# The last batch's softmax division moved to VectorE, and the end of attention reordered

### What does this kernel compute?

```python
def attention(h, Wqkv, bqkv, Wproj, bproj):
    B, L, _ = h.shape                                   # 4, 1024, 512
    qkv = (h @ Wqkv + bqkv).reshape(B, L, 3, H, HD)     # H = 16, HD = 32
    q, k, v = jnp.moveaxis(qkv, 2, 0)
    attn = jnp.einsum('blhd,bmhd->bhlm', q, k) * HD ** (-0.5)
    attn = jax.nn.softmax(attn, axis=-1)
    out = jnp.einsum('bhlm,bmhd->blhd', attn, v).reshape(B, L, D)
    return out @ Wproj + bproj
...
x = x + gate_msa * attention(h)
```

### What does the change do?

For the last batch (`divided`) the product of value sums and reciprocals is issued by VectorE right behind the sum and the reciprocal, and no longer by GpSimd. At the end, the transposes of the first 512 rows stand ahead of the last step's value product and go to the four `work` tiles, where they had gone to the two `s_exp` tiles behind it; the transposes of the second 512 rows stand behind two of the first four projections, and VectorE's split and gated products follow the same order.

```diff
--- before.py
+++ after.py
@@ -278,6 +278,10 @@
         n, i = divmod(8 * h + r + 8 + SM_AHEAD, 8)
         return (n, i) if n < H or not last else None
 
+    def divided(b):
+
+        return b == NB - 1
+
     def v_places(half, j, lo_part):
 
         d = slice(0, HD) if lo_part else slice(HD, 2 * HD)
@@ -670,22 +674,30 @@
             pe.wait_ge(k_rows, NST)
             for b in range(NB):
                 window(b)
-            for r in range(8 - LAG, 8):
-                use_pair(NB - 1, H - 1, r)
-
-            for u in range(NT):
+            def tail_rows(u, places):
+
                 pe.wait_ge(o_ready, NB * 2 * H - 1 + u)
                 for fc in range(KC):
-                    if u or fc >= 2:
-                        pe.wait_ge(r_lo, R_END + KC * u + fc - 1)
-                    transpose_chunk(s_exp[fc % 2][:], lambda g: o_rows[:, TG * u + g, :], fc).then_inc(tp_full, 1)
-                pe.wait_ge(r_lo, R_END + KC * (u + 1))
-                for g in range(TG):
-                    if u:
-                        pe.wait_ge(wk_free, g + 1)
-                    if u == 0 and g == 0:
-                        pe.wait_ge(gate_in, NB * 32)
-                    projection(work(g), TG * u + g, range(KC)).then_inc(wk_full, 1)
+                    if fc >= len(places):
+                        pe.wait_ge(r_lo, R_END + KC * u + fc - len(places) + 1)
+                    transpose_chunk(places[fc % len(places)], lambda g: o_rows[:, TG * u + g, :], fc).then_inc(tp_full, 1)
+
+            def tail_projection(n):
+                if n >= TG:
+                    pe.wait_ge(wk_free, n - TG + 1)
+                pe.wait_ge(r_lo, R_END + KC * (n // TG + 1))
+                projection(work(n % TG), n, range(KC)).then_inc(wk_full, 1)
+
+            for r in range(8 - LAG, 7):
+                use_pair(NB - 1, H - 1, r)
+            tail_rows(0, [work(g) for g in range(TG)])
+            use_pair(NB - 1, H - 1, 7)
+            pe.wait_ge(gate_in, NB * 32)
+            for n in range(2):
+                tail_projection(n)
+            tail_rows(1, [s_exp[g][:] for g in range(2)])
+            for n in range(2, GPB):
+                tail_projection(n)
 
         @block.scalar
         def _(act):
@@ -815,7 +827,7 @@
             for u in range(NT):
                 for fc in range(KC):
                     act.wait_ge(tp_full, NT * KC + KC * u + fc + 1)
-                    high(r_hi, [(s_exp[fc % 2][:], h_hi[u][:, fc, :])])
+                    high(r_hi, [(s_exp[fc % 2][:] if u else work(fc), h_hi[u][:, fc, :])])
 
         @block.gpsimd
         def _(pool):
@@ -850,9 +862,9 @@
                             residual(b, task[1], gated_done, (b - 1) * 8 + task[1] + 1)
                         if h in (2, 3) and r == 1 and not last:
                             inverse_deviation(b + 1, h - 2)
-                        if r == 4 and (h or b):
+                        if r == 4 and (h or b) and not divided(b if h else b - 1):
                             normalise(b if h else b - 1, (h - 1) % H, 1)
-                        if r == 7:
+                        if r == 7 and not divided(b):
                             normalise(b, h, 0)
                         if r in DVE_PAIRS:
                             continue
@@ -872,7 +884,6 @@
                 pool.wait_ge(k_rows, e + 1)
             for b in range(NB):
                 window(b)
-            normalise(NB - 1, H - 1, 1)
             for n in range(GPB):
                 residual(NB, n, wk_free, n + 1)
 
@@ -1015,11 +1026,21 @@
 
                 n = b * (2 * H) + 2 * h + half
                 dve.wait_ge(pv_done, b * (8 * H) + 8 * h + 4 * (half + 1) + RING)
-                if n >= 2:
+                if divided(b):
+                    dve.wait_ge(o_ready, n)
+                elif n >= 2:
                     dve.wait_ge(o_ready, n - 1)
                 nc.vector.tensor_reduce(o_sum[half][:], pv[:, :, 0:2 * HD].rearrange("p g (s d) -> p g d s", s=2),
                                         AX_X, ALU.add).then_inc(sum_done, 1)
                 nc.vector.reciprocal(inv_l[half][:], pv[:, :, VW - 1]).then_inc(inv_done, 1)
+                if divided(b):
+                    if h % KC == 0 and b:
+                        dve.wait_ge(bg_full, bg_at[b, ("o", half, h // KC)] + 1)
+                    dve.wait_ge(sum_done, n + 2)
+                    dve.wait_ge(inv_done, n + 2)
+                    nc.vector.tensor_tensor(o_rows[:, TG * half:TG * (half + 1), h * HD:(h + 1) * HD], o_sum[half][:],
+                                            inv_l[half][:].unsqueeze(2).to_broadcast([P, TG, HD]),
+                                            ALU.mult).then_inc(o_ready, 1)
 
             def window(b):
                 last = b == NB - 1
@@ -1093,16 +1114,22 @@
                 take_max(0, 1, i)
             for b in range(NB):
                 window(b)
-            low_part(NB - 1, H - 1, 7)
-            take_pv(NB - 1, H - 1, 1)
-
-            for u in range(NT):
+            def tail_low(u):
                 for fc in range(KC):
                     dve.wait_ge(r_hi, R_END + KC * u + fc + 1)
-                    norm_low(s_exp[fc % 2][:], r_lo, u, fc)
-                for g in range(TG):
-                    n = TG * u + g
-                    gated_product(NB, n, work(g), wk_full, NT * 3 * KC + n + 1, wk_free)
+                    norm_low(s_exp[fc % 2][:] if u else work(fc), r_lo, u, fc)
+
+            def tail_gated(n):
+                gated_product(NB, n, work(n % TG), wk_full, NT * 3 * KC + n + 1, wk_free)
+
+            low_part(NB - 1, H - 1, 7)
+            tail_low(0)
+            take_pv(NB - 1, H - 1, 1)
+            for n in range(2):
+                tail_gated(n)
+            tail_low(1)
+            for n in range(2, GPB):
+                tail_gated(n)
 
 
 def feed_forward(nc, ctx, t, dram):
```

### Where does the old version spend its time?

The page is one execution under the profiler, slowest core; times in us unless marked ns, Lnnn a source line. Parts: engine busy times, 40 slices in busy tenths (PEclk is TensorE's granted clock), DMA queues, the critical chain, the costliest instruction groups (busy, mean ns, idle before and its releaser), DMA issues.

```text
span 2721.7 us, 47279 instructions
## 1 busy us (share of the span) xinstructions
PE 2572.5 (95%) x19228; PEld 1303.9 (48%) x19228; DVE 1697.8 (62%) x2466; ACT 993.5 (37%) x1722; POOL 1193.5 (44%) x791
## 2 busy tenths in 40 slices
PE   8788999999999998987699999999999999999997
PEld 3334565555555554444244444444444444444443
DVE  4378778887788778784573655436554365533654
ACT  4236556565556556554331121112211122111221
POOL 1057778987899779997201210002100021000310
PEclk9799999999999999998799999999999999999999
DMA  3131002210221102111431001000010000100001
GB/s 142 55 128 58 20 24 83 71 25 21 73 72 33 25 19 58 48 44 38 179 124 62 9 8 70 1 1 9 9 71 1 1 9 8 71 1 1 9 8 70
DMA packets 47479, 119.45 MB, mean 44 GB/s; under 512 B 10031, under 2 KB 10183, under 8 KB 41854
## 3 DMA queue, kind: packets, MB, share of 16 engines
q1 hardware_dynamic: 46238, 116.26, 13.2%
q10 hardware_dynamic: 1024, 0.13, 0.0%
HBM read 72.04 MB, written 18.96 MB: 33 GB/s over the span
## 4 chain that ended last, share of the span: by engine, by line
PE 50%; DVE 1%; DMA 0%; issue 0%; POOL 0%; DVEq 0%; POOLq 0%
PE hid L1288 24%; PE acc L1303 24%; PE tp L1268 2%; DMA fx<-x_dram 0%; DVE fh_lo L1423 0%; DVE fh_hi L1421 0%; DVE fgated L1476 0%; DVE fstats L1444 0%; DVE wf_lo L1432 0%; DVE xn L1459 0%; POOL frstd L1389 0%; DVE fx L1479 0%; DVE fmv L1449 0%; DVE fvar_eps L1451 0%; DVEq L1477 0%
## 5 line engine op out<-in xcount | busy, mean ns | idle before, releaser
L861 POOL TENSOR_TENSOR p_lo<-p 128x1024 f16<-128x1024 f32 x448 | 877.8, 1979 | 264.7 <-ACT p L767 264.4
L1005 DVE TENSOR_REDUCE neg_max<-s_max 128x1 bf16<-128x1024 f32 x512 | 616.6, 1219 | 168.6 <-PE s_max L552 161.0
L767 ACT ACTIVATE p<-s_exp 128x512 f32<-128x512 f32 x1024 | 562.6, 596 | 399.7 <-PE s_exp L569 389.8
L1338 ACT ACTIVATE fr<-hid,cols 128x512 f32<-128x512 f32 x256 | 176.1, 688 | 967.3 <-PE hid L1288 963.5
L1389 POOL TENSOR_TENSOR frstd<-fvar_eps,minus_half 128x4 f32<-128x4 f32 x25 | 25.6, 1023 | 1073.4 <-DVE fvar_eps L1451 1073.4
L1421 DVE CAST a_hi<-fr 128x512 f16<-128x512 f32 x256 | 123.2, 481 | 566.9 <-ACT fr L1338 564.3
L1288 PE MATMUL hid<-fh_hi,wf_hi 128*128 128x512 f16 x1024 | 389.1, 380 | 6.6 <-DVE fh_lo L1423 6.6
L1288 PE MATMUL hid<-fh_lo,wf_hi 128*128 128x512 bf16 x1024 | 389.1, 380 | 0.0
L1288 PE MATMUL hid<-fh_hi,wf_lo 128*128 128x512 f16 x1024 | 388.9, 380 | 0.0
L1303 PE MATMUL acc<-wf_hi,a_hi 128*128 128x512 f16 x1024 | 388.1, 379 | 0.0
L1303 PE MATMUL acc<-wf_lo,a_hi 128*128 128x512 bf16 x1024 | 388.1, 379 | 0.0
(11 more groups left out here) (192 smaller groups left out, 3018.6 us busy)
## 6 DMA issues: line engine op xcount, KB each, us to landing
fx<-x_dram SPq DMA_DIRECT2D x10, 1024.0 KB, 4.8
fgates<-in_w SPq DMA_DIRECT2D x10, 1024.0 KB, 4.8
xt<-in_x SPq DMA_DIRECT2D x8, 1024.0 KB, 9.2
q_st<-qk_hi SPq DMA_DIRECT2D x128, 64.0 KB, 2.0
k_st<-qk_hi SPq DMA_DIRECT2D x128, 64.0 KB, 2.0
xr<-in_x SPq DMA_DIRECT2D x32, 256.0 KB, 3.4
x_dram<-xr SPq DMA_DIRECT2D x32, 256.0 KB, 2.4
out<-fx SPq DMA_DIRECT2D x8, 1024.0 KB, 5.2
```

Of the source, the lines that this page charges most:

```text
L767: nc.scalar.activation(p32[:, r % RING, i % 2, :], s_exp[i % 2][:], ACT.Exp, scale=SCALE).then_inc(exp_done, 1)
L861: nc.gpsimd.tensor_tensor(p_lo[r % RING][:].rearrange("p c n -> p (c n)"), flat, flat.bitcast(BF16)[:, 1::2], ALU.subtract).then_inc(lo_po ...
L1005: nc.vector.tensor_reduce(neg_max[:, e, i:i + 1], s_max[(SM_USES * h + i) % 2][:], AX_XY, ALU.max, negate=True).then_inc(sm_free, 1)
L1338: nc.scalar.activation(r32[n % 4][:], src, func, bias=bias, scale=scale).then_inc(r32_full, 1)
```

### How long did it take before?

| | before |
|---|---|
| median of 3 runs | 2724.24 us (2723.3 to 2734.74) |
| the profiled execution | 2723.52 us, span 2721.7 us |
| TensorE busy over the span | 2572.5 us (95%) |
| VectorE / ScalarE / GpSimd busy | 1697.8 / 993.5 / 1193.5 us |
| last batch's attention, from about 1018 us | its last value sums 1272.74 us, last residual 1310.5 us |

### What did the forecast say?

GpSimd was taken to bound the last batch's attention, where most of the change acts. Savings of 15 us there and 3 + 2 us at attention's end sum to 20 us: 2704 us, 8 in 10 between 2694 and 2717.

### Did it help?

New time over old: 1.003, so close to no change.

The kernel with the change took 2736.9 us (median of 17 runs, 2725.65 to 2752.77) where the kernel before, run beside it, took 2728.15 us (17 runs, 2723.3 to 2735.61): a ratio of 1.003, with a 95% interval of 1.0017 to 1.0043. It is slower by about 8 us, where 20 us less had been forecast.

What follows compares the result with a forecast made beforehand.

Steps and rivals of the forecast that it cites:

- GpSimd, busy for 50.00 of 50 us, bounds the last batch: Last batch's attention: GpSimd, 234.1 of 240 us busy, sets the pace; without the products at most about 20 us come out.
- A product of 128x128 on VectorE with its waits costs 0.3 us: Last batch, VectorE: estimated from a 128x512 product of 0.69 us; 9 us for 30, leaving VectorE some 40.4 of 50 us.
- three quarters of the gain remain: Last batch's attention: three closely matched engines hand work on in order, so 15 of the 20 us are counted.
- The end of attention gives 5 us: Path from transposes to split to projection at attention's end: reordering saves 3 us and about 2 us.
- ahead of the first gated product: End of attention: first 512 rows transposed and split beside the last value product, bringing the first projection forward about 2 us.
- in the gap between two gated products: Between fourth and fifth gated product, 7.6 us: two projections behind the transposes leave some 1.5 of TensorE's 4.6 us standstill, saving 3.
- The feed-forward part moves as it is: After attention: the feed-forward part is untouched and moves forward by as much as the 20 us saved before it.
- The strongest way to end slower: Last batch: 32 products delay TensorE's maxima, 0.4 us each, 13 us against 5 won: 2732 us; slower by over 0.5%: 0.04.

### Why was the prediction wrong?

**The main cause** of the measured outcome: on VectorE the product of value sums and reciprocals does not take the 0.3 us that were estimated but 0.95 us on average, because it reads two SBUF tiles and waits while a GpSimd residue runs. Of the 32 products in the trace 31 came during a residue, and all 31 ended 0.15 to 0.18 us behind its end; the one that met no residue took 0.29 us. VectorE is in order, so the maxima behind the product come late, and they are what TensorE's next scores wait for: 10.3 us in 15 of the last batch's 16 heads, where it had been 1.6. Three measurements give the price, all with the end of attention reordered. With an operation of 0.29 us from one SBUF tile in the product's place, behind the same waits, the kernel ran 0.28% faster than before; with one of 0.95 us, 0.17% slower; with the product itself, of 0.29 to 1.97 us, 0.30% slower. So of some 16 us between the first and the last the length alone makes up some 12, and the rest is within the noise of these runs.

The Trainium skill says of this, in "SBUF — State Buffer", section "Who interferes with whom", that a VectorE instruction with two SBUF inputs contends with a GpSimd instruction that reads SBUF and that the later one blocks until the other is done, while one with at most one SBUF input does not contend outside certain modes. The traces agree: the product from two SBUF tiles took 0.29 to 1.97 us, with one input in PSUM 0.424 to 0.426 us, and a product that came 0.16 us behind the start of a GpSimd residue ended 0.14 us behind its end.

Point by point:

- *GpSimd, busy for 50.00 of 50 us, bounds the last batch; taking 20 us of products off it brings 15 us.* This step failed. With no product on any engine these 15 heads took 231.3 us, where with all of them on GpSimd they had taken 232.3 (end reordered) and 233.2 (before), and the whole kernel 2718.1 us against 2719.8 with the end reordered alone. Of the room that GpSimd got, part was lost to longer residues (2011 ns each for 1944) and part became waiting for exponentials (13.5 us for 5.3). So GpSimd was full and yet not what held the heads back; which wait sets their pace once the products are gone was not settled. Only behind the last row of maxima did the relief show: from there to GpSimd's last residue 20.0 us in the changed kernel (1284.7 to 1304.71), 22.8 before (1248.3 to 1271.14).
- *A product of 128x128 on VectorE with its waits costs 0.3 us, 9 us for 30.* The term was mis-sized. At its least the product alone is 0.29 us (an operation of that length with its waits came to 0.41), but on average 0.95. VectorE's own residues, which collide in the same way, went from 1730 to 2127 ns. Together VectorE's busy time in 15 heads rose from 189.0 to 220.0 us, not by 9. The estimate was scaled from the gated product, which takes one of its inputs from PSUM and is never stretched (673 to 691 ns in the last batch); the row that would have warned is that of VectorE's residues, which have two SBUF inputs and spread from 1.21 to 2.98 us in the trace of before.
- *TensorE, VectorE and GpSimd come within a few per cent of one another, so three quarters of the gain remain.* The closeness was right and the conclusion was not: VectorE had room for some 7 us more in the 15 heads (196.0 us busy with the operation of 0.29 us in the product's place, heads of 232.0 us), and beyond that the heads were longer, though not in step: 246.5 us at 212.3 busy (product taken from PSUM), 243.6 at 217.6 (operation of 0.95 us), 249.5 at 220.2 (products alone moved) and 253.1 at 220.0 (the whole change).
- *The end of attention gives 5 us.* The sum is right, 4.6 us between the two traces, but in part by luck, since both of its terms were off: 3.1 us ahead of the first gated product, where 2 were forecast, and 1.5 in the gap between two gated products, where 3 were. The end reordered alone made the kernel 8.1 us faster by the medians and saved 2.5 us there in its trace.
- *The feed-forward part moves as it is.* Right: from the last gated product of attention to the end 1412.6 us before and 1412.8 after.
- *The strongest way to end slower: products on VectorE hold up the maxima, 13 us against 5, 2732 us.* This is what happened, with 17 us for the 32 products (0.30% slower with them, 0.33% faster with none); the forecast had given slower by over 0.5% 4 chances in 100, and within 0.5%, where it ended, 21. With the products alone moved the kernel took 15.7 us more, with the end alone reordered 8.1 us less.

TensorE's granted clock fell too: over the 15 heads it was 0.95 of full speed after and 0.99 before, and 0.90 in the 50 us from 1100, in which it went to the lower of its two levels (1.2 of 2.4 GHz) for short stretches, as from 1113.2 to 1119.8 us. The forecast had no term for it. It follows from the length of VectorE's operation and does not come first: with the operation of 0.29 us in the product's place the clock was 0.99, with that of 0.95 us 0.97. But it adds to the price. TensorE's busy time for the same matmuls grew from 206.55 to 215.58 us, so by estimate 9 of the 20 us that the heads became longer are matmuls at the lower clock, and most of the rest is the longer wait for maxima; with the products alone moved it is 5.5 of 16.3 us, with the operation of 0.95 us 5.1 of 10.4. No run holds the clock, so this split was not tested.

The profiled execution after stands 15.9 us above its median, mainly, it seems, because of two waits of VectorE, some 7 us each, in the middle batches, which the change doesn't touch. The heads began 1.9 us later than in the trace of before ahead of the first wait, 9.3 us behind it and 16.4 us behind the second; the section on what was not expected shows one of them.

### What carries over to other kernels?

Ahead of moving a VectorE operation beside a busy GpSimd, look where its inputs lie: with two in SBUF its price is not its own length alone but also the wait for the GpSimd instruction that is running, and the spread between least and largest duration of a like operation in the same trace shows it. That an engine is 100% busy in a ring of in-order engines that hand work to each other does not say that relieving it helps; leaving the work out altogether measures in one run about what a move can bring. A change of two parts with opposite effects is worth splitting: here the end of attention alone is 0.23% faster, and the move of the products should be left out.

### What did the runs show that was not expected?

A VectorE operation can lose to several GpSimd operations in a row. In batches 1 and 2 of the profiled execution after, one residue on VectorE took 7.03 and 7.04 us. Timelines of VectorE and GpSimd after, around the first:

```profile
541.74 7.03 DVE L1022 TENSOR_TENSOR p_lo<-p 128x1024 f16<-128x1024 f32 x1
...
540.87 1.27 POOL L843 TENSOR_TENSOR xr<-gated,xr 128x512 f32<-128x512 f32 x1
542.11 5.58 POOL L873 TENSOR_TENSOR p_lo<-p 128x1024 f16<-128x1024 f32 x3
```

At the same place in the kernel before:

```profile
539.86 1.50 DVE L1011 TENSOR_TENSOR p_lo<-p 128x1024 f16<-128x1024 f32 x1
...
539.00 1.27 POOL L831 TENSOR_TENSOR xr<-gated,xr 128x512 f32<-128x512 f32 x1
540.23 8.44 POOL L861 TENSOR_TENSOR p_lo<-p 128x1024 f16<-128x1024 f32 x4
```

In both VectorE's operation comes while GpSimd's residual (`xr`) is running, 0.87 us behind its start after and 0.86 before. Before, VectorE's operation was done 1.1 us behind the residual's end, and GpSimd's next residue took 2.88 us, where its least is about 1.88: it was GpSimd that waited. After, GpSimd went on with three residues back to back, and VectorE's operation ended 1.1 us behind the third. "Who interferes with whom" of the Trainium skill's "SBUF — State Buffer" has the order of issue decide which of the two blocks; here the operation that was waiting already was passed over three times. No run tells why it was served at the next change of instruction in one execution and not in the other. In none of the other seven traces did a residue on VectorE take over 3 us. Such waits may also be what spreads the times of both kernels, 12 us before and 27 us after; that was only argued.
